# Values of 1024 tokens by seven half-size products instead of eight, their input sums formed by GpSimd

## What was changed

A block of 1024 tokens (X, as 2 x 2 blocks B of 512 inputs by 512 tokens, of eight chunks) is multiplied with WV (2 x 2 blocks A of 512 by 512) by Strassen's scheme in Winograd's form: seven products of half size in place of eight. Four sums of weight blocks (S1 to S4) are made once at the start (GpSimd adds, ScalarE and DVE split them) and spilled with the three plain blocks. Four sums of token blocks (T1 to T4) are made for each pair of chunks by GpSimd from the transposed parts; ScalarE and DVE split each into high and low. Two of the products accumulate in PSUM on what is there; three results are kept in float32 and added to a later product by DVE. Keys are computed as before, now in two groups of 16 units; in the first group the units run over tokens 0 to 511 and then 512 to 1023, in the second the two halves alternate and share a weight load. All streamed weights go through one ring of four buffers of 512 KB.

```diff
-    wvs_d = ext("wv_s", [2, EC, 128, E], BF16, "Internal")
+    wvs_d = ext("wv_s", [7, 4, 128, E], BF16, "Internal")
...
+        ring = [a1(f"ring{i}", [128, 2 * E]) for i in range(4)]
+        tf = [a1(f"tf{i}", [128, 512], F32) for i in range(3)]
...
+    PROD = [("A11", "B11", 0, True, "keep", "C11"),
+            ("A12", "B21", 1, True, "add", "C11"),
+            ("S2", "T2", 0, False, "keep", "C12"),
+            ("S3", "T3", 0, False, "keep", "C22"),
+            ("A22", "T4", 0, False, "last", "C21"),
+            ("S1", "T1", 1, True, "add", "C22"),
+            ("S4", "B22", 1, False, "add", "C12")]
+    STAT_AT = {0: 5, 2: 6, 4: 7, 7: 8, 9: 9, 11: 10, 13: 11}
+    HIGH_AT = {0: 4, 1: 5, 3: 6, 5: 7, 8: 8, 10: 9, 12: 10, 14: 11}
+    LOW_AT = {0: 4, 1: 5, 3: 6, 5: 7, 8: 8, 10: 9, 12: 10, 14: 11}
+    CHUNK_UNDER = {0: 12, 1: 13, 2: 14, 3: 15}
+    def sums_at(G, w):
+        if G:
+            return [w]
+        return [i for i in (2 * (w - 9), 2 * (w - 9) + 1) if w >= 9]
...
+    # SyncE
+    def wait_used(eng, n):
+        kind, s, G, a, b = items[n]
+        if kind == "V":
+            wait_full(eng, "V", s, G, a, 3)
         else:
+            wait_full(eng, "KG", s, G, 1 if G else a, b)
+        def prepare(s, m):
+            transpose(s, m)
+            if m + 2 < NCH:
+                load_x(s, m + 2)
+            spill(s, m)            # begins with wait_lt(SY, s, m), as before
+            for w, (h, e) in enumerate(kg_units(0)):
+                ...
+                if w + 3 < 2 * EC:
+                    if ("KG", s, 0, *kg_units(0)[w + 3]) in item:
+                        feed("KG", s, 0, *kg_units(0)[w + 3])
+                else:
+                    feed("V", s, 0, 0, min(1, w + 3 - 2 * EC))
+                ...
+                if w in LOW_AT:
+                    prepare(s, LOW_AT[w])
+            for k in range(7):
+                if k < 6:
+                    feed("V", s, 0, k + 1, 1)
+                else:
+                    feed("KG", s, 1, 0, 1)
+                if k in CHUNK_UNDER:
+                    prepare(s, CHUNK_UNDER[k])
...
+    # GpSimd
+        def input_sums(s, g, c):
+            ...
+            GP.tensor_tensor(tf[0], b12[:, 0], b11[:, 0], ALU.subtract)
+            then(GP.tensor_tensor(tf[1], b12[:, 1], b11[:, 1], ALU.subtract))
+            GP.tensor_tensor(tf[0], tf[0], tf[1], ALU.add).then_inc(g_t, 1)
+            GP.wait_ge(g_t, n + 1)
+            then(GP.tensor_tensor(tf[1], b22[:, 0], tf[0], ALU.subtract))
+            GP.tensor_tensor(tf[1], tf[1], b22[:, 1], ALU.add).then_inc(g_t, 1)
+            GP.wait_ge(g_t, n + 2)
+            then(GP.tensor_tensor(tf[2], tf[1], b11[:, 0], ALU.subtract))
+            GP.tensor_tensor(tf[2], tf[2], b11[:, 1], ALU.subtract).then_inc(g_t, 1)
+            GP.wait_ge(v_tl, n + 1)
+            then(GP.tensor_tensor(tf[0], b21[:, 0], tf[1], ALU.subtract))
+            GP.tensor_tensor(tf[0], tf[0], b21[:, 1], ALU.add).then_inc(g_t, 1)
...
+    # TensorE
+        def value(s, g, k):
+            for c in range(4):
+                ...
+                wait_empty(T, *key)
+                for j in range(4):
+                    if c == 0 and j % 2 == 0:
+                        wait_item(T, n)
+                    ...            # three matmuls of 512 columns
...
+    # ScalarE
+        def sum_hi(s, g, i):
+            SC.wait_ge(g_t, n + 1)
+            SC.copy(b_op(g, T_NAMES[i % 4], i // 4)[:, 0],
+                    tf[(0, 1, 2, 0)[i % 4]]).then_inc(a_th, 1)
+                for k in range(7):
+                    for c in range(4):
+                        value_step(s, g, k, c)
+                        if g == 0 and k == 0 and c < 2:
+                            sum_hi(s, 0, 14 + c)
+                        if g == 0 and k in CHUNK_UNDER and c == 2:
+                            norm(s, CHUNK_UNDER[k])
...
+    # DVE, in the last key unit of the first half of a group of 16
+        def copy_first(s):
+            V.wait_ge(hs_out[0], 16)
+            V.wait_ge(hs_out[1], 16)
+            for c in range(4):
+                t = V.tensor_copy(flat(v[:, c]), flat(first_home(s)[:, c]))
+            t.then_inc(v_cp, 1)
```

More of the change, by code:

```diff
@@ L75, in build_nc @@
         wkh, wkl = a0("wkh", [128, EC * E]), a0("wkl", [128, EC * E])
[L76 to L83, removed]
+        hb = a0("hb", [128, EC, 2, 2, 4, 128])
+        with contextlib.ExitStack() as k00:
+            wst = [k00.enter_context(nc.sbuf_tensor(f"wst{i}", [128, E], F32)).ap()
+                   for i in range(4)]
+        vso = a0("vso", [128, 7, 2, 512])
+        a0("vgap", [128, 1024])
+        vst = a0("vst", [128, 2, E], F32)
+        vsum = a0("vsum", [128, 4, 512], F32)
+    kg = sb("kg", [128, EC, 4, 2, 512], BF16)
+    v = sb("v", [128, NCH, 2, 2, 512], BF16)
     with contextlib.ExitStack() as k1:
@@ L106, in build_nc @@
         yy = a2("yy", [128, E], F32)
[L110 to L123, removed]
@@ new lines, in up, with x_buf, ln_buf, first_home @@
+    def up(s, m):
+        return s > 0 and m < 4
+    def x_buf(s, m):
+        return flat(v[:, 12 + m % 2]).bitcast(F32) if up(s, m) else xin[m % 2]
+    def ln_buf(s, m):
+        t = flat(v[:, 14 + m % 2]) if up(s, m) else ln
+        return t.rearrange("p (h a c) -> p h a c", h=2, a=2)
+    def first_home(s):
+        return v[:, 8:12] if s else ltA
+    def xt(s, m):
+        G, h, c = place(m)
+        if h == 0:
+            return v[:, 8 + c] if G else first_home(s)[:, c]
+        return ko[:, c, 0:2] if G else kg[:, c, 2:4]
@@ L228, in fills @@
             nxt = s + 1 < NSEQ
[L229 to L232, removed]
+            for G in range(2):
+                for h, e in kg_units(G)[N_TAIL if s and not G else 0:]:
+                    yield ("KG", s, G, h, e), 0
+                for k in range(7):
                     for c in range(4):
-                        yield ("V", s, g, h, c), 2
+                        yield ("V", s, G, k, c), 0
             for i in range(-1, NCH + 1):
@@ L273, in wait_empty, with wait_item, wait_lo, wait_lt @@
             eng.wait_ge(free[bank[key]], before[key])
-    h_slot, h_cnt, cnt = {}, {}, [0] * 3
+    H_UP = 4
+    item, items = {}, []
     for s in range(NSEQ):
[L277 to L287, removed]
-        else:
-            eng.wait_ge(v_lo, chunk(s, g, c) + 1 - 4 * s)
-    def wait_lt(eng, s, g, c):
-        n = chunk(s, g, c)
-        eng.wait_ge(lt_in[n % 2], 16 * (n // 2 + 1))
[L296 to L304, removed]
+        for G in range(2):
+            for h, e in kg_units(G):
+                if G == 0 and h == 0 and (s == 0 or e < H_UP):
+                    continue
+                if G == 1 and h == 1:
+                    continue
+                item["KG", s, G, h, e] = len(items)
+                items.append(("KG", s, G, h, e))
+            for k in range(7):
+                for r in range(2):
+                    item["V", s, G, k, r] = len(items)
+                    items.append(("V", s, G, k, r))
+    def wait_item(eng, n):
+        eng.wait_ge(ring_in[n % 4], 16 * (n // 4 + 1))
+    def wait_used(eng, n):
+        kind, s, G, a, b = items[n]
+        if kind == "V":
+            wait_full(eng, "V", s, G, a, 3)
+        else:
+            wait_full(eng, "KG", s, G, 1 if G else a, b)
+    def wait_lo(eng, s, m):
+        if up(s, m):
+            eng.wait_ge(g_lo, 4 * (s - 1) + m + 1)
+        else:
+            eng.wait_ge(v_lo, s * NCH + m + 1 - 4 * s)
+    def wait_lt(eng, s, m):
+        n = s * NCH + m
+        eng.wait_ge(lt_in[n % 2], 16 * (n // 2 + 1))
+    def wait_spilled(eng, s, m):
+        for k in range(2):
+            eng.wait_ge(lt_out[k], 16 * ((s * NCH + m + 1) // 2))
+    def wait_ln_read(eng, s, m):
+        if up(s, m):
+            if m >= 2:
+                wait_lt(eng, s, m - 2)
+        elif m > (4 if s else 0):
+            wait_lt(eng, s, m - 1)
     def wait_pt(eng, u):
@@ L373, in transpose, with load_x @@
[L373 to L384, removed]
+        def load_x(s, m):
+            n = s * NCH + m
+            if up(s, m):
+                if m >= 2:
+                    wait_lo(SY, s, m - 2)
+                else:
+                    wait_full(SY, "AV", s - 1, NCH - 4, 1)
+            elif s and m in (4, 5):
+                wait_full(SY, "SC", s - 1, NCH - 1, len(pieces(NCH - 1)) - 1)
+            elif m >= 2:
+                wait_lo(SY, s, m - 2)
+            c = ORD[m]
+            ld(x_buf(s, m), x_d[s, c * 128:(c + 1) * 128, :], x_in[n % 2])
@@ new lines, in load_h_up, with transpose @@
+        def load_h_up(e, s):
+            if e == 0:
+                wait_full(SY, "SC", s - 1, NCH - 4, n_pieces(NCH - 4) - 1)
+                SY.wait_ge(hs_out[0], 16)
+            ld(kg[:, 4 + e, 2:4].rearrange("p t a c -> p (t a c)"), h_d[e], hk_in[e])
+        def transpose(s, m):
+            n = s * NCH + m
+            G, h, c = place(m)
+            wait_lo(SY, s, m)
+            if m == 4 and s == 0:
```

(196 more changed lines are left out.)

550 lines of the change are left out of this document (249 added, 301 removed).

## What the kernel has to compute

```python
x = x + layernorm(attn(layernorm(x), WQ, WK, WV))      # x: (16, 2048, 1024) f32
x = x + layernorm(ffn(layernorm(x), w_int8, scale, bias))

def attn(x, WQ, WK, WV):
    q, k, v = x @ WQ.T, x @ WK.T, x @ WV.T             # all 1024 wide
    scores = (q @ k.T) * 1024 ** -0.5                  # causal mask
    return softmax(masked) @ v

def ffn(x, w_int8, scale, bias):
    x_norm = x * rsqrt(mean(x * x) + 1e-6)
    x_q = round(x_norm * s).clip(-128, 127) / s        # s = 127 / absmax of the row
    return x_q @ (w_int8 * scale).T + bias
```

## The kernel as it stood

| | before |
|---|---|
| time, median of 3 (lowest to highest) | 1656.06 us (1654.4 to 1945.17) |
| span of the profiled execution, slowest core | 1652.6 us |
| spans of the 8 cores | 1643.6 to 1652.6 us |
| TensorE matmuls, busy | 1581.0 us, 96% |
| VectorE (DVE), busy | 716.1 us, 43% |
| ScalarE (ACT), busy | 372.0 us, 23% |
| GpSimd (POOL), busy | 141.2 us, 9% |
| mean granted TensorE clock, slowest core | 0.982 |
| mean DMA traffic | 131 GB/s |

### One profiled run, no edit

The page is one execution under the profiler, slowest core; times in us unless marked ns, Lnnn a source line. Parts: engine busy times, 40 slices in busy tenths (PEclk is TensorE's granted clock), DMA queues, the critical chain, the costliest instruction groups (busy, mean ns, idle before and its releaser), DMA issues.

```text
span 1652.6 us, 21529 instructions; the slowest of 8 cores (1643.6 to 1652.6 us)
## 1 busy us (share of the span) xinstructions
PE 1581.0 (96%) x7552; PEld 732.0 (44%) x7552; DVE 716.1 (43%) x1480; ACT 372.0 (23%) x698; POOL 141.2 (9%) x123
## 2 busy tenths in 40 slices
PE   7989999999999999999988999999999999999992
PEld 3434444444444444445433444444444454444441
DVE  4432322220234665665764222221024655656664
ACT  4432323220111122212322222221011221122111
POOL 0000000000110101111221000000010101101111
PEclk9999999999999999999998999999999999999996
DMA  7697676663343435445772747673342443534332
GB/s 214 180 290 210 160 194 160 184 146 95 117 120 67 104 82 117 71 107 117 190 209 77 186 114 177 160 180 107 116 141 61 93 95 88 109 82 110 68 89 63
DMA packets 230394, 216.90 MB, mean 131 GB/s; under 512 B 177808, under 2 KB 177808, under 8 KB 230288
## 3 DMA queue, kind: packets, MB, share of 16 engines
q1 hardware_dynamic: 221216, 182.49, 45.5%
q0 software_dynamic: 9072, 33.03, 6.3%
HBM read 130.55 MB, written 41.94 MB: 104 GB/s over the span
## 4 chain that ended last, share of the span: by engine, by line
PE 80%; DVE 8%; DMA 4%; issue 4%; ACT 3%; SPq 0%; POOL 0%; DVEq 0%; ACTq 0%; POOLq 0%
PE ps L677 7%; PE ps L676 7%; PE ps L678 7%; PE ps L660 7%; PE ps L661 7%; PE ps L662 7%; PE ps L696 6%; PE ps L694 6%; PE ps L695 6%; PE ps L730 5%; PE ps L718 4%; PE ps L717 4%; PE ps L716 4%; DMA qt<-qn 2%; PE ps L629 1%
## 5 line engine op out<-in xcount | busy, mean ns | idle before, releaser
L695 PE MATMUL ps<-kgl,qb 128*128 128x512 bf16 (+3 forms) x640 | 219.2, 347 | 0.0
L694 PE MATMUL ps<-kgh,qb 128*128 128x512 bf16 (+3 forms) x640 | 219.2, 347 | 0.0
L696 PE MATMUL ps<-kgh,qb 128*128 128x512 bf16 (+3 forms) x640 | 218.9, 347 | 0.0
L716 PE MATMUL ps<-vh,pt 128*128 128x512 bf16 x544 | 206.2, 379 | 0.0
L717 PE MATMUL ps<-vl,pt 128*128 128x512 bf16 x544 | 206.2, 379 | 0.0
L718 PE MATMUL ps<-vh,pt 128*128 128x512 bf16 x544 | 206.2, 379 | 0.0
L676 PE MATMUL ps<-wvs,lt 128*128 128x512 bf16 x448 | 169.8, 379 | 0.0
L677 PE MATMUL ps<-wvs,lt 128*128 128x512 bf16 x448 | 169.8, 379 | 0.0
L678 PE MATMUL ps<-wvs,lt 128*128 128x512 bf16 x448 | 169.8, 379 | 0.0
L730 PE MATMUL ps<-wfb,qt 128*128 128x512 bf16 x512 | 124.0, 398 | 34.5 <-DMA qt<-qn 34.2
L975 DVE TENSOR_TENSOR kgl<-ps,kgh 128x512 bf16<-128x512 f32 x64 | 44.3, 692 | 246.2 <-ACT kgh L820 246.2
(11 more groups left out here) (119 smaller groups left out, 2043.4 us busy)
## 6 DMA issues: line engine op xcount, KB each, us to landing
wvs<-wv_s SPq DMA_DIRECT2D x128, 256.0 KB, 3.5
hs<-h_s SPq DMA_DIRECT2D x40, 512.0 KB, 3.7
xc<-x POOLq DMA_DIRECT2D x32, 512.0 KB, 5.0
qb<-q_s SPq DMA_DIRECT2D x32, 512.0 KB, 5.1
out<-yy POOLq DMA_DIRECT2D x31, 512.0 KB, 5.8
xin<-x SPq DMA_DIRECT2D x28, 512.0 KB, 5.2
q_s<-lt SPq DMA_DIRECT2D x28, 512.0 KB, 4.5
wst<-wq SPq DMA_DIRECT2D x8, 512.0 KB, 6.2
```

The lines of the kernel that those rows point to most:

```text
L694: T.matmul(ps[:, 0:w], q[:, 0, j], kgh[:, r], start=(j == 0), stop=False)
L695: T.matmul(ps[:, 0:w], q[:, 0, j], kgl[:, r], start=False, stop=False)
L696: t = T.matmul(ps[:, 0:w], q[:, 1, j], kgh[:, r], start=False, stop=(j == EC - 1 and k + 1 < len(ws)))
L716: T.matmul(ps, hi, vh[:, o], start=(b == 0), stop=False)
```

## Expected

The prediction took TensorE to bound the changed stage: 1656 us before, less 41 us for 192 matmuls, plus 14 us of waits in the first blocks, gave 1629 us, range 1613 to 1648.

## Timing with the edit

The edit cost 3.0% of the run time.

The kernel took 1705.38 us (median of 4; before, on the same chip, 1655.23 us). The ratio to the kernel before is 1.0301, 95% interval 1.028 to 1.0323: slower by 3%, or 50 us. The prediction was 1629 us. Some executions fall into a slower state, with a lower granted clock on one die or both (1887 us among the four here); the ratios leave them out.

The account below looks back on a forecast made before the run.

Parts of the forecast that it names:

- TensorE bounds the stage, and 192 matmuls less save 41 us: Key and value stage: TensorE busy throughout at clock 1.00; 192 of 1536 value matmuls removed, 0.215 us each, saves 41 us.
- What stands against it lies in the first block of each sequence; the second loses nothing: First 1024 tokens: 4 to 9 us lost per sequence; second block, without chunks to prepare, one sum per key unit: nothing.
- The sum: 1656 - 41 + 14 us, the 14 for late value weights alone: Whole kernel: 1656 us before, less 41 us of matmuls, plus 14 us of waits in both sequences, gives 1629 us.
- The SyncE queue is the stricter chain: a chunk is prepared before the weights of the product after next are issued, 18 to 20 us after the product's start: First block, products 0 to 3: weights land at 22 to 24 us, where TensorE wants them at 20.7.
- ScalarE would normalize late behind GpSimd's sums: First block: ScalarE waits in order for GpSimd's sums, some 6 us behind by the fourth pair, so normalizes chunks later.
- GpSimd takes some 12 us for a pair of chunks: First block: nine operations 10.7 us, with handover of split sums some 12 us, where two key units last 10.3 us.
- TensorE does not wait for sums directly: First block: the first sum is needed only 20.7 us after the values begin, so GpSimd's lateness causes no direct wait.
- What a wait costs: First blocks: late weights counted as 4 to 9 us lost per sequence, 14 us in all; no lower-clock term given.
- The strongest way to the other side: 1685 us, by slow GpSimd sums and a reordered queue: First blocks' keys and values wait 35 us each, giving 1685 us; chance 0.05 of slower by over 2%.

## Looking back

### Why the prediction was wrong

It forecast 1629 us; the kernel took 1705.4 us, slower by 3%, where before it took 1655.

**The main cause.** In the first 1024 tokens of each sequence, and just ahead of the first, TensorE waits for work that the change put on the queues of SyncE, ScalarE and GpSimd. That cost 91 us, against the 41 us that the 192 matmuls were worth: its waits for keys and values grew by 76 us in the profiles, from 15.3 to 91.2, and the rest is matmuls at the lower clock after them. It has two large parts, and runs on the chip showed both. One is the making of the weight sums at the start. With the loads, sums and splits of three of its four rounds left out the kernel took 1.0168 times the time before, 23 us less than with the whole change; with the order of the weight loads put right as well, leaving the rounds out was worth 29 us (1675.9 to 1646.5 us), and leaving out three of the four stores 10 us more (to 1636.6). The other is the order of the SyncE queue: with each load of streamed weights issued ahead of the chunk preparation (transpose, load of x, spill), and all the work kept, the kernel took 1675.9 us, 29 us less. GpSimd's rate is the third and smallest part: with four operations in place of nine for each pair of chunks the whole change took 11 us less (1694.3 us), and the kernel without three rounds and with the weights first 13.5 us less (1633.0 us).

Step by step:

- *TensorE bounds the stage, and 192 matmuls less save 41 us.* Right. In the second 1024 tokens of each sequence TensorE did not wait and was granted a clock of 1.00; in sequence 1 their 720 matmuls took 155 us, where 1024 tokens took 166 us before.
- *What stands against it lies in the first block of each sequence; the second loses nothing.* Right as to the place, but for 6.4 us that TensorE waits longer ahead of the first key unit.
- *The sum: 1656 - 41 + 14 us, the 14 for late value weights alone.* This is the step that failed, by leaving a term out. The forecast had nothing for making the weight sums, which cost some 39 us by the runs above (29 for three of the four rounds, 10 for three of the four stores). They go through one staging buffer: store seven parts (1.8 MB), load the next quarter behind them (11.2 us to land, where the ring loads take 4.4), four sums by GpSimd, two splits, in rounds of 30 us, of which the last two fall among the key units. ScalarE waited 18.6 us there for a load while finished keys stood in both banks, and TensorE 18.3 us for a bank. The Trainium skill, "TensorE: Matmul & The Clock Gate", section "Architectural detail: the array is 16× 32×32, not 1× 128×128", says that ScalarE and VectorE take their queues strictly in order. The trace agrees: the key copy that stood behind the wait began 30 us after the last.
- *The SyncE queue is the stricter chain: a chunk is prepared before the weights of the product after next are issued, 18 to 20 us after the product's start.* Right as a mechanism, too small in size. In sequence 2 they were issued 22.7 us after it, and product 2 started after a wait of 4.25 us. The forecast put the loss at 14 us in all; issuing the weights first gave back 29 us over both sequences, 17 of them in sequence 2 by its profile. The forecast said that ScalarE would normalize late behind GpSimd's sums, but reckoned the normalization from the third result, 7.8 us after the product's start; it began 12.4 us after it. Missed was that the same order also holds back the weights of the key units (9.9 us of waits).
- *GpSimd takes some 12 us for a pair of chunks.* It took 14.3 to 14.5. In a pair of 14.3 us the nine operations were 11.8 us where 10.7 was taken (1.15 to 2.35 us each, the longer ones beside DVE's), the gaps between them 0.8, and a wait for DVE's split 1.65. The forecast gave this lateness no term of its own; it was worth 11 to 13.5 us. "TensorE does not wait for sums directly" held: no wait for a sum is in its list.
- *What a wait costs.* The forecast took waits at face value. The granted clock fell to 0.87 of full speed over the first key block: its 384 matmuls took 40.4 us too long, of which 31.6 are waits and the rest matmuls at the lower level. The Trainium skill, "TensorE: Matmul & The Clock Gate", section "HAM oscillation — how this bites in real kernels", tells that a TensorE left waiting for DMA between bursts starts the next burst at half clock. The trace agrees for the longer waits: after those of 5.2, 18.3 and 6.1 us the first matmul lasted 0.58 us in place of 0.38, after those of 1.6 and 0.4 us 0.38; the granted clock was 0.87 here and 0.96 and 0.92 in sequence 2's first block, against 1.00 where nothing waits.
- *The strongest way to the other side: 1685 us, by slow GpSimd sums and a reordered queue.* It came closer in time, but by causes that were worth some 42 us together (29 for the queue's order, 13.5 for GpSimd) where it reckoned with 70; the weight set-up was not named.

What stays open: with one round of sums and weights first, adding either four operations or one store gave 1633 and 1636.6 us. Together they were not tried; if the two gains add, that kernel takes some 1623 us (an estimate), against 1614 by the count of matmuls, and what the last 9 us are is not shown. A set-up that makes all the sums and hides them was not tried either.

### What to carry to other kernels

When an algorithm trades matmuls for sums, cost its set-up and its buffers as carefully as its products: draw each queue in order and write beside every wait what stands behind it, in the once-only stages too. On an in-order DMA queue, issue a load as soon as its slot is free, ahead of any transfer that waits for a compute engine; here that order alone was worth 29 of 1705 us. And a saving on an engine that is busy throughout is only had where its feeders have slack: the same seven products saved their full 10.3 us (48 matmuls) in each second block, which had one sum for each key unit and no chunks to prepare.

### What the runs showed of the hardware

- GpSimd and DVE slow each other down. DVE's subtraction of two SBUF operands (128x1024) took 1.22 us in the kernel before, and the same in the kernel after where no GpSimd operation ran beside it, but up to 2.19 us beside GpSimd's sums; the split of a sum (128x512) ran from 0.68 to 1.66 us; GpSimd's own 1.15 us grew to as much as 2.03 us, and its 1.26 us to 2.35 us. DVE's operations with one of their two operands in PSUM stayed at 0.69 us beside GpSimd's sums. The Trainium skill, "GPSIMD Engine Reference", section "8. Key points", says that the two share SBUF interfaces and contend when DVE reads two SBUF inputs. The trace agrees.
- For one operation of 512 columns GpSimd needed 1.15 to 1.26 us alone, DVE 0.68 us. The Trainium skill, "GPSIMD Engine Reference", section "3.1 Elementwise — side-by-side cycle accounting", states 2.6 cycles for each element against about 1. The trace agrees in direction, with a ratio of 1.7 to 1.9 for whole instructions.
- A DMA transpose holds the issuing queue longer when large transfers were issued shortly ahead of it. For a chunk of 128 tokens it was mostly some 2 us, 3.1 to 6.7 us where two loads of 512 KB had been issued 2 to 3 us before, and 6.0 to 13.4 us within 10 us of a store of 1.8 or 2 MB; for the same chunk it was 12.1 us with and 3.4 us without the store. The queue issued its next load only when the transpose had ended.
